# Correlation and KO placed between feed-forward chunks, KE and Q inside the last group, two VectorE operations reordered

### What is the reference?

```python
x = x + autocorrelation(layernorm(x), ctx, ctx)   # L = 128 positions, 8 heads of 128 features
x = x + ffn(layernorm(x), A, B, Wr)

# autocorrelation, for each head and feature
corr = ifft(fft(q) * conj(fft(k))).real            # over the positions
w, idx = top_k(corr, 9); w = softmax(w)            # nine delays
out = sum_i w[i] * v[min(idx[i] + pos, L - 1)]

# ffn: 64 experts of rank 16, 16 chosen for each position
G = softmax of the 16 largest of (x @ Wr.T), zero elsewhere
out = 2 * einsum(einsum(x, A) * G, B)
```

### What does the change do?

On TensorE, the correlation and KO of a unit move ahead of h group 1 in half 0, and behind the third chunk of the first half of `y` in half 1; before they stood behind h group 1 and behind that half of `y`. KE and Q of the next unit move from the end of the unit into its last group: ahead of chunk 4 of h group 0, and ahead of chunk 5 of the second half of `y`. On ScalarE, `ke_i` is copied right after `ke_r`, ahead of the copies of `w` and of the transposed operand. On VectorE, `x2` goes ahead of the product `we`, the sum of `zf` ahead of the product `wo`, and the gating of h group 1 behind `choose_delays`.

```diff
@@ -359,9 +359,11 @@
                                                    act_in[:, (4 * h + c) * L:(4 * h + c + 1) * L], ident)
                     last.then_inc(t_mm, 1)
 
-            def h_group(g, j):
+            def h_group(g, j, unit_after=None):
                 lo, hi = GROUPS[g]
                 for c in range(NC):
+                    if g == 0 and c == 4 and unit_after is not None:
+                        start_unit(unit_after)
                     if g == 2 and c % 4 == 0:
                         pe.wait_ge(t_hi, 4 * j + c // 4 + 1)
                         pe.wait_ge(t_lo, 4 * j + c // 4 + 1)
@@ -369,8 +371,12 @@
                                  (aw[0][:, c, lo:hi], aw[1][:, c, lo:hi]), c == 0, c == NC - 1)
                 last.then_inc(h_mm, 1)
 
-            def y_half(h, j):
+            def y_half(h, j, unit_after=None, correlated=None):
                 for c in range(NC):
+                    if h == 1 and c == 5 and unit_after is not None:
+                        start_unit(unit_after)
+                    if h == 0 and c == 3 and correlated is not None:
+                        correlate(correlated)
                     if h == 0 and c % 4 == 0:
                         pe.wait_ge(t_hi, 4 * j + c // 4 + 3)
                         pe.wait_ge(t_lo, 4 * j + c // 4 + 3)
@@ -396,6 +402,17 @@
                 three(P_Q[:, :], const("even_fwd"), pair(q_op), True, True).then_inc(q_mm, 1)
 
             start_unit(0)
+
+            def correlate(u):
+
+                pe.wait_ge(zc, u + 1)
+                pe.wait_ge(ke_r_out, u + 1)
+                pe.wait_ge(ke_i_out, u + 1)
+                for t in range(NT):
+                    last = nc.tensor.matmul(P_CORR[:, t * L:(t + 1) * L], zf[:, t * L:(t + 1) * L], corr_inv,
+                                            start=True, stop=True)
+                last.then_inc(corr_mm, 1)
+                three(P_KO[:, :], const("odd_fwd_v"), pair(c_op), True, True).then_inc(ko_mm, 1)
 
             def body(m, k, att, back, ffn, more):
                 i = 2 * m + k
@@ -453,32 +470,24 @@
                         after(pe, result, 2 * j)
                         pe.wait_ge(x2, 2 * i - 2 if back else 2 * ROWS)
                         h_group(2, j)
+                        if att:
+                            correlate(u)
                         h_group(1, j)
                     if ffn and s == 1:
                         if isinstance(m, int) and i == 2:
                             pe.wait_ge(lo_staged, len(jobs) - NC)
-                        y_half(0, j)
-                    if att:
-
-                        pe.wait_ge(zc, u + 1)
-                        pe.wait_ge(ke_r_out, u + 1)
-                        pe.wait_ge(ke_i_out, u + 1)
-                        for t in range(NT):
-                            last = nc.tensor.matmul(P_CORR[:, t * L:(t + 1) * L], zf[:, t * L:(t + 1) * L], corr_inv,
-                                                    start=True, stop=True)
-                        last.then_inc(corr_mm, 1)
-
-                        if not ffn:
-                            after(pe, ko_out, u)
-                        three(P_KO[:, :], const("odd_fwd_v"), pair(c_op), True, True).then_inc(ko_mm, 1)
+                        y_half(0, j, correlated=u if att else None)
+                    if att and not ffn:
+                        after(pe, ko_out, u)
+                        correlate(u)
                     if ffn and s == 0:
                         pe.wait_ge(x2, 2 * i - 1 if back else 2 * ROWS)
-                        h_group(0, j)
+                        h_group(0, j, u + 1 if att else None)
                     if ffn and s == 1:
                         if isinstance(m, int) and i == 2:
                             pe.wait_ge(lo_staged, len(jobs))
-                        y_half(1, j)
-                    if att and (s == 0 or more):
+                        y_half(1, j, u + 1 if att and more else None)
+                    if att and (s == 0 or more) and not ffn:
                         start_unit(u + 1)
 
             iterations(pe, body)
@@ -529,6 +538,10 @@
                         after(act, e_real, u - 1)
                         copy(ke_r[0:HALF, s, :], P_KE[0:HALF, :])
                         copy(ke_r[HALF:L, s, :], P_KE[0:HALF, :]).then_inc(ke_r_out, 1)
+                        after(act, e_terms, u - 1)
+                        copy(ke_i[0:HALF, s, :], P_KE[HALF:L, :])
+                        nc.scalar.activation(ke_i[HALF:L, s, :], P_KE[HALF:L, :], ACT.Copy, scale=sign[HALF:L, :])\
+                            .then_inc(ke_i_out, 1)
                     if prev:
                         act.wait_ge(wt_mm, v + 1)
                         after(act, wo_mm, v)
@@ -549,10 +562,6 @@
                         after(act, zc, u)
                         swapped(qs, P_Q).then_inc(q_swapped, 1)
 
-                        after(act, e_terms, u - 1)
-                        copy(ke_i[0:HALF, s, :], P_KE[HALF:L, :])
-                        nc.scalar.activation(ke_i[HALF:L, s, :], P_KE[HALF:L, :], ACT.Copy, scale=sign[HALF:L, :])\
-                            .then_inc(ke_i_out, 1)
                     if prev:
                         act.wait_ge(we_mm, v + 1)
                         after(act, ze, v)
@@ -800,24 +809,25 @@
                         dve.wait_ge(ke_r_out, u + 1)
                         dve.wait_ge(q_swapped, u + 1)
                         tt(zf[:, :], P_Q[:, :], ke_r[:, s, :], ALU.mult).then_inc(q_real, 1)
+                    if back:
+
+                        dve.wait_ge(out_mm, z + 1)
+                        dve.wait_ge(res_in[1 - k], 16 * (m + k))
+                        half = res[:, 1 - k, s * CH:(s + 1) * CH]
+                        tt(half, half, P_OUT[s][:, :], ALU.add).then_inc(x2, 1)
                     if prev:
                         after(dve, ze_lo, v)
                         dve.wait_ge(we_swapped, v + 1)
                         tt(we[:, :], P_WE[:, :], ke_r[:, 1 - s, :], ALU.mult).then_inc(e_real, 1)
+                    if att:
+                        dve.wait_ge(q_real, u + 1)
+                        dve.wait_ge(q_terms, u + 1)
+                        tt(zf[:, :], zf[:, :], qs[:, :], ALU.add).then_inc(zc, 1)
+                    if prev:
                         after(dve, zo_lo, v)
                         dve.wait_ge(wo_swapped, v + 1)
                         dve.wait_ge(ko_out, v + 1)
                         tt(wo[:, :], P_WO[:, :], ko_r[:, :], ALU.mult).then_inc(o_real, 1)
-                    if back:
-
-                        dve.wait_ge(out_mm, z + 1)
-                        dve.wait_ge(res_in[1 - k], 16 * (m + k))
-                        half = res[:, 1 - k, s * CH:(s + 1) * CH]
-                        tt(half, half, P_OUT[s][:, :], ALU.add).then_inc(x2, 1)
-                    if att:
-                        dve.wait_ge(q_real, u + 1)
-                        dve.wait_ge(q_terms, u + 1)
-                        tt(zf[:, :], zf[:, :], qs[:, :], ALU.add).then_inc(zc, 1)
                     for n in jobs_of(m, i, s, 0):
                         stage_lo(n)
                     if s == 1 and back:
@@ -828,11 +838,10 @@
                     if ffn and s == 0:
                         gates(j)
                         gate_h(2, j)
-                    if ffn and s == 0:
-                        gate_h(1, j)
                     if att:
                         choose_delays(u, P_CORR)
                     if ffn and s == 0:
+                        gate_h(1, j)
                         gate_h(0, j)
                     if ffn and s == 1:
                         add_up(0, j, k)
```

More of the change, by code:

```diff
@@ L802, in body @@
                         tt(zf[:, :], P_Q[:, :], ke_r[:, s, :], ALU.mult).then_inc(q_real, 1)
[L803 to L810, removed]
                     if back:
@@ L816, in body @@
                         tt(half, half, P_OUT[s][:, :], ALU.add).then_inc(x2, 1)
+                    if prev:
+                        after(dve, ze_lo, v)
+                        dve.wait_ge(we_swapped, v + 1)
+                        tt(we[:, :], P_WE[:, :], ke_r[:, 1 - s, :], ALU.mult).then_inc(e_real, 1)
                     if att:
@@ L820, in body @@
                         tt(zf[:, :], zf[:, :], qs[:, :], ALU.add).then_inc(zc, 1)
+                    if prev:
+                        after(dve, zo_lo, v)
+                        dve.wait_ge(wo_swapped, v + 1)
+                        dve.wait_ge(ko_out, v + 1)
+                        tt(wo[:, :], P_WO[:, :], ko_r[:, :], ALU.mult).then_inc(o_real, 1)
                     for n in jobs_of(m, i, s, 0):
```

### Where does the old version spend its time?

How to read it: one execution, slowest core, us unless ns; L and a number is a source line. 1 busy time by engine, 2 the same in 40 slices (tenths; PEclk the granted TensorE clock), 3 DMA queues, 4 the chain that set the end, 5 groups by cost and what they waited for, 6 DMA issues and landing times.

```text
span 1359.0 us, 24056 instructions
## 1 busy us (share of the span) xinstructions
PE 1244.8 (92%) x6464; PEld 1031.9 (76%) x6464; DVE 1081.3 (80%) x3492; ACT 982.5 (72%) x1762; POOL 824.5 (61%) x774
## 2 busy tenths in 40 slices
PE   2559999999999999999999999999999999999998
PEld 2337788778778877878877787888778788777886
DVE  6788888888888888888788878878887887888742
ACT  6767777777777777777777777777777877877630
POOL 2656576566557656656765765676576567557620
PEclk9969999999999999999999999999999999999999
DMA  6221111101111110111111011111101111110000
GB/s 201 97 86 55 63 63 40 63 23 62 62 62 62 39 62 23 62 62 62 62 39 62 23 62 62 62 62 39 62 23 62 62 62 60 40 58 28 32 32 31
DMA packets 29438, 77.04 MB, mean 57 GB/s; under 512 B 4320, under 2 KB 4448, under 8 KB 29408
## 3 DMA queue, kind: packets, MB, share of 16 engines
q1 hardware_dynamic: 29408, 76.69, 16.1%
HBM read 59.90 MB, written 16.78 MB: 56 GB/s over the span
## 4 chain that ended last, share of the span: by engine, by line
DVE 45%; PE 23%; issue 18%; ACT 12%; DVEq 1%; DMA 0%; SPq 0%; ACTq 0%; POOL 0%; POOLq 0%
PE bank L348 7%; DVE w L714 6%; PE bank L350 6%; PE bank L349 6%; DVE rest L701 5%; DVE rest L709 5%; DVE top L696 4%; DVE next L705 4%; ACT wo_s L489 3%; ACT qs L489 3%; DVE stats L687 3%; DVE t_lo L795 3%; DVE act_in L726 2%; PE bank L467 2%; DVE w L720 2%
## 5 line engine op out<-in xcount | busy, mean ns | idle before, releaser
L348 PE MATMUL bank<-aw_hi,t_hi 128*128 128x288 f32 (+1 forms) x768 | 252.5, 329 | 1.1 <-DVE t_lo L795 1.1
L350 PE MATMUL bank<-aw_hi,t_lo 128*128 128x288 f32 (+1 forms) x768 | 252.6, 329 | 0.0
L349 PE MATMUL bank<-aw_lo,t_hi 128*128 128x288 f32 (+1 forms) x768 | 252.4, 329 | 0.0
L650 POOL TENSOR_TENSOR qs<-qs,ke_i 128x512 f32<-128x512 f32 x64 | 82.7, 1293 | 276.6 <-ACT ke_i L554 276.6
L348 PE MATMUL bank<-bt_hi,t_hi 128*128 128x512 f32 x512 | 203.1, 397 | 1.7 <-DVE t_lo L795 1.1
L350 PE MATMUL bank<-bt_hi,t_lo 128*128 128x512 f32 x512 | 203.3, 397 | 0.0
L349 PE MATMUL bank<-bt_lo,t_hi 128*128 128x512 f32 x512 | 203.2, 397 | 0.0
L348 PEld LDWEIGHTS bank<-aw_hi,t_hi 128*128 128x128 f32 x768 | 144.7, 188 | 14.2 <-issue 1.3
L349 PEld LDWEIGHTS bank<-aw_lo,t_hi 128*128 128x128 f32 x768 | 144.7, 188 | 12.9
L350 PEld LDWEIGHTS bank<-aw_hi,t_lo 128*128 128x128 f32 x768 | 144.8, 188 | 11.5
L583 ACT ACTIVATE w<-bank,neg_max 128x128 f32<-128x128 f32 x256 | 73.0, 368 | 109.4 <-DVE rest L701 109.4
(11 more groups left out here) (113 smaller groups left out, 3459.9 us busy)
## 6 DMA issues: line engine op xcount, KB each, us to landing
xa<-x SPq DMA_DIRECT2D x32, 512.0 KB, 3.2
c<-ctx SPq DMA_DIRECT2D x64, 256.0 KB, 3.4
res<-x SPq DMA_DIRECT2D x32, 512.0 KB, 3.6
out<-y SPq DMA_DIRECT2D x32, 512.0 KB, 2.9
y<-b_t SPq DMA_DIRECT2D x10, 256.0 KB, 2.6
res<-a_t SPq DMA_DIRECT2D x6, 256.0 KB, 4.1
y<-a_t SPq DMA_DIRECT2D x5, 256.0 KB, 3.4
act_in<-a_t SPq DMA_DIRECT2D x5, 256.0 KB, 4.3
```

Source lines behind the costliest of these rows:

```text
L348: nc.tensor.matmul(dst, st[0], mv_[0], start=start, stop=False)
L349: nc.tensor.matmul(dst, st[0], mv_[1], start=False, stop=False)
L350: return nc.tensor.matmul(dst, st[1], mv_[0], start=False, stop=stop)
L650: tt(qs[:, :], qs[:, :], ke_i[:, s, :], ALU.mult).then_inc(q_terms, 1)
```

### How long did it take before?

| what | value |
|---|---|
| median of 3 runs | 1358.38 us (1356.9 to 1360.94) |
| the profiled execution's own time | 1360.85 us |
| its span | 1359.0 us |
| mean granted TensorE clock | 0.987 |
| busy: TensorE / weight loads / VectorE / ScalarE / GpSimd | 92% / 76% / 80% / 72% / 61% |
| the chain that ended last: VectorE / TensorE / issue / ScalarE | 45% / 23% / 18% / 12% |

### Did it help?

The edit hardly moved the run time (-0.25%).

The changed kernel takes 1355.09 us at the median of 15 runs (1353.97 to 1358.94); the kernel before takes 1358.38 us. The ratio is 0.9975, 95% interval 0.9967 to 0.9982: 3.3 us faster where 36 us had been forecast.

The account below looks back on a forecast made before the run. TensorE was taken as nearly full, its waits (1.58 us a row, about 30 rows) putting 47 us within reach; about 0.4 us stays in half 1, so 1.2 us per row, 36 us, gives 1322 us, range 1304 to 1346.

Parts of the forecast that it names:

- The waits for `w` close: TensorE, steady rows: the idle time for `w`, 1.00 us ahead of half 0 and 0.41 us ahead of half 1, would go.
- The delays are chosen about 2 us earlier in half 0 and 2 to 3 in half 1: VectorE: `choose_delays` would begin some 2 us earlier in half 0 and 2 to 3 us in half 1.
- About 0.4 us stays ahead of `act_in` in half 1, and the wait for `t_lo` with it: TensorE, half 1: about 0.4 us of waiting would stay, for `act_in` instead of `w`, plus the 0.17 us for `t_lo`.
- The copies of `ke_i` do not delay `wt_hi`: ScalarE: `ke_i` copies (0.59, 0.68 us) fit before `w`'s transposes end; otherwise 1.27 us delay per half, near 1387 us.
- So 1.2 us gained per row, 36 us in all: TensorE, steady rows: 1.2 us of the 1.58 us idle per row gained over about 30 rows, giving 1322 us.

### Why was the prediction wrong?

The main cause: TensorE traded its wait for `w` for a new one, ahead of the correlation. The correlation was moved up in each half to where `zf` was expected to be done, but in half 0 `zf` was not done there: the moved `x2` ahead of it waited for the load of the residual, and the sum of `zf` then fell beside a product of GpSimd and had to wait for its end. By the trace, TensorE lost 0.76 us per row at that point (the correlation starts 0.89 us behind the matmul before it, 667.49 to 668.38, at a pace of 0.13), and 0.19 us in half 1 (0.42 at a pace of 0.23); the row gained only 0.30 us, 39.75 to 39.45, where 1.2 had been counted.

Point by point:

- *The waits for `w` close.* Right. They took 1.00 and 0.41 us per row before, and none is left.
- *The delays are chosen about 2 us earlier in half 0 and 2 to 3 in half 1.* Nearly right: 1.7 and 2.1 us, counted from the half's transposes (12.74 to 11.04, and 11.47 to 9.36).
- *About 0.4 us stays ahead of `act_in` in half 1, and the wait for `t_lo` with it.* Right: 0.35 and 0.16 us in the row read.
- *The copies of `ke_i` do not delay `wt_hi`.* Right in the steady part: ScalarE had finished them and stood idle 0.57 to 0.64 us for the transposes of `w`, as in half 1 of the row read:

```profile
680.91 0.60 ACT L498 ACTIVATE wt_hi<-bank 128x512 fp32r<-128x512 f32 x1 [0.57 <-PE bank L431]
```

- *So 1.2 us gained per row, 36 us in all.* This step failed. The sum, 1.58 us of idle time less 0.4 that stays, had no term for a wait at the correlation's new place: the moved `x2`, which adds the attention's output to the residual, was never asked what it waits for. VectorE works in order, and `x2` now stood ahead of `we` and of the sum of `zf`. In half 0 it needs the residual, whose load is issued only once the row before is added up; VectorE waited 1.16 to 1.68 us for it. (A smaller slip: the 0.17 us ahead of `t_lo`, said to stay, was not taken off. With it the sum is 1.0 us per row, 30 us.)

Two things made the delay as large as it was, and the runs show both. With `x2` of half 0 alone put back behind the product `wo`, TensorE's wait at the correlation in half 0 went and the kernel took 1345.4 us. With `x2` left where it was, and GpSimd alone held still until the sum was done, the sum lasted 0.68 us instead of 1.35 in the row read and the kernel took 1346.5 us. The late `x2` had pushed the sum beside GpSimd's next product, and there it had to wait for that product's end: in all of 25 rows of the changed kernel the sum ended 7.97 to 8.00 us behind the row's first transpose, though its start varied by 0.53 us. With the residual's load issued 0.6 us earlier at the median, `x2` began 0.5 us earlier, the sum ended where it had in 22 of 25 rows, and the kernel took 1353.4 us. In the other 3 rows the sum just got ahead of GpSimd's product, lasted 0.68 us, and half 0 took 19.05 us instead of 19.91.

The Trainium skill (SBUF — State Buffer, "Who interferes with whom") says that a VectorE instruction with two SBUF inputs and a GpSimd instruction that reads SBUF share a port under an exclusive lock. The traces agree: the sum, with both inputs in SBUF, lasts 0.68 us with GpSimd still and 0.76 to 1.82 beside it, while `we`, with one input in PSUM, keeps its 0.68 us beside GpSimd.

That the early place of the correlation turned the late sum into lost time is shown as well: with the correlation of half 0 put back behind h group 1, and all else as changed, the kernel took 1338.3 us. With `x2` back, a second limit showed. KE in the last group came before the exponentials had read the bank that it writes, and TensorE lost 0.50 us there; with `x2` back and KE and Q one chunk later as well, the row took 38.57 us and the kernel 1328.7 us, 30 us less than before. This second limit belongs to the order with `x2` back, and by the traces it has the same source as the first: there the product that forms the gate fell beside an operation of GpSimd and lasted 1.25 us, so that the delays were chosen no earlier than in the changed kernel (from 11.08 us behind the first transpose on, against 11.04). In the 3 rows named above, with the order of the change, that product lasted 0.35 us in the row read, the delays were chosen from 9.87 us on, KE waited for nothing, and half 0 was as short as with both edits. So most of the gain that was forecast was in reach of this change, and the late sum of half 0 held it back. That VectorE as a whole had become the limit, its 40 us of further busy time being the reason, is refuted by the run of 1328.7 us: in it VectorE is busy longer still, 1143.3 us against 1121.4.

Not settled: the first units, ahead of the steady part. The transposes of `w` that came at 164.51 us before came at 167.47 after, so 3 of the 9 us that 0.30 us per row gives in 30 rows were lost there. Of this, 1.3 to 1.7 us is there by the fourth transposes, ahead of any feed-forward work, in the changed kernel and in the two others that run the same list up to there (100.10, 100.27 and 100.47 us, 98.78 before). The transposes that came at 164.51 us before came at 164.91 us with the correlation of half 0 put back, and at 164.79 with `x2` back and KE and Q later, nearly as early. TensorE's granted clock differs in these stretches: from 101 to 124 us its mean was 1.00 of full speed in these two traces, 0.91 in the changed kernel and 0.95 before, and from 30 to 53 us 0.57 in the changed kernel and 1.00 before. The clock may have a part in the loss; no run shows it. In the steady part (200 to 1280 us) the granted clock was 1.00 in every trace, so it has none in the times of the halves.

### What carries over to other kernels?

Before an operation is moved up in an engine's list "into its waits", read what it waits for itself: all that stands behind it inherits that wait. A consumer moved up to where its input is due leaves no slack for an input that is late, so look for the step that would be last at the new place, not for the one that was last at the old. Look also at what runs beside it on the other engines: a few hundredths of a microsecond decided here whether the sum took 0.68 us or 1.8. And once one wait is gone, the next event on the same bank or buffer may stand within half a microsecond behind it.

### What did the runs show of the hardware?

A VectorE operation with two SBUF operands, the sum of `zf`, ended 0.54 to 0.56 us behind the end of the GpSimd operation that it fell beside, wherever it began, in all rows read: in half 0 it lasted 0.76 us before the change, 1.22 with `x2` back, 0.84 to 1.36 in the changed kernel and up to 1.82 with the earlier load. Where it began 0.04 us ahead of GpSimd's product it lasted 0.68 us, and that product 1.78 us instead of 1.29. The profile books the blocked time as busy time of the engine and names no wait.

The 40 us of further busy time of VectorE came without one more instruction. By instruction, the sum of `zf` took 25 us more (49.2 to 74.6 in all), `neg_max`, an operation on 128x4, 21 us more (29.5 to 50.7), the product for `w` 14 us more, and the product that forms the gate 17 us less. No run holds GpSimd still beside `neg_max` and the product for `w`, so its part in these is not shown.

The residual's load, issued 0.6 us earlier at the median and with the store right behind it, let `x2` start 0.5 us earlier: from issue to start it was 4.0 us instead of 3.8. Whether the store has a part in this is not shown.
